# The small experts of one layer: all 32 computed for every node, or one computed for each node after a sort by expert

**Profiler page.** How to read it: one execution, slowest core, us unless ns; L and a number is a source line. 1 busy time by engine, 2 the same in 40 slices (tenths; PEclk the granted TensorE clock), 3 DMA queues, 4 the chain that set the end, 5 groups by cost and what they waited for, 6 DMA issues and landing times. The chain is left out here.

```text
span 8116.4 us, 97816 instructions
## 1 busy us (share of the span) xinstructions
PE 5962.4 (73%) x19831; PEld 3492.1 (43%) x19832; DVE 3623.2 (45%) x8772; ACT 1680.5 (21%) x4350; POOL 3219.4 (40%) x3264
## 2 busy tenths in 40 slices
PE   4768868876678877762993001899986997888599
PEld 0133333343433346652882001555554564333377
DVE  8954444444566666662115001555545002344333
ACT  0010020023267731111220001223232121000133
POOL 1047737740066657742002774455510000377200
PEclk9955566568789977775996555899997998765599
DMA  3023333330000023331551211333310002333200
GB/s 139 0 80 103 102 68 102 103 61 11 13 8 1 1 63 99 95 60 59 186 186 55 55 53 34 90 90 89 89 39 5 16 0 67 120 102 102 59 2 16
DMA packets 345813, 532.72 MB, mean 66 GB/s; under 512 B 125384, under 2 KB 252200, under 8 KB 344632
## 3 DMA queue, kind: packets, MB, share of 16 engines
q0 software_dynamic: 142592, 347.52, 16.1%
q1 hardware_dynamic: 203064, 183.67, 7.4%
HBM read 434.54 MB, written 96.41 MB: 65 GB/s over the span
## 5 line engine op out<-in xcount | busy, mean ns | idle before, releaser
L666 PE MATMUL ps<-work 128*128 128x256 f32 x2688 | 1478.9, 664 | 319.5 <-DMA work<-table,work 170.6
L650 POOL DMA_INDIRECT work<-table,work x896 | 871.4, 973 | 692.3 <-ACT work L641 421.5
L666 PEld LDWEIGHTS ps<-work 128*128 128x128 f32 x2688 | 641.4, 294 | 1156.5 <-DMA work<-table,work 411.8
L686 DVE TENSOR_TENSOR sums<-sums,ps 128x256 f32 x1344 | 565.1, 420 | 982.5 <-PE ps L666 587.0
L603 PE MATMUL ps<-ident,work 128*128 128x128 f32 x650 | 113.0, 337 | 814.0 <-ACT work L592 811.5
L2190 POOL DMA_INDIRECT work<-table,work x448 | 455.3, 1016 | 377.7 <-PE ps L2225 266.4
L650 POOL DMA_INDIRECT work<-table_rel,work x448 | 438.9, 980 | 355.6 <-ACT work L641 220.0
L1591 POOL DMA_INDIRECT wide<-table_gat,work x448 | 479.2, 1070 | 193.1 <-issue 131.8
L1478 POOL DMA_INDIRECT work<-table_max,work x448 | 443.1, 989 | 184.7 <-issue 111.1
L1495 PE MATMUL ps<-wide,work 128*128 128x512 f32 x896 | 490.1, 630 | 0.0
L499 POOL DMA_INDIRECT rec<-work,wide x416 | 403.0, 969 | 130.6 <-issue 126.5
(11 more groups left out here) (431 smaller groups left out, 9614.6 us busy)
## 6 DMA issues: line engine op xcount, KB each, us to landing
wide<-in_L_ffn_W SPq DMA_DIRECT2D x64, 1024.0 KB, 5.6
work<-table,work POOLq DMA_INDIRECT x1344, 2.8
table_rel<-wide SPq DMA_DIRECT2D x20, 1024.0 KB, 4.4
rec<-work POOLq DMA_DIRECT2D x7, 2176.0 KB, 7.0
work<-rec SPq DMA_DIRECT2D x112, 136.0 KB, 2.1
work<-in_edge_attr SPq DMA_DIRECT2D x52, 256.0 KB, 2.9
rows_in<-work POOLq DMA_DIRECT2D x11, 768.0 KB, 10.5
work<-rows_in SPq DMA_DIRECT2D x32, 256.0 KB, 5.6
```

The source lines that it names most:

```text
L650: nc.gpsimd.indirect_dma_start(rows[:, q, :], None, table, bass.IndirectOffsetOnAxis(ap=idx[:, q:q + 1], axis=0)).then_inc(gathered[q], 16)
L666: mm = nc.tensor.matmul(bank(u, s), S[:, q, :], rows[:, q, :], start=True, stop=True)
L686: v.tensor_tensor(at, at, bank(u, s), ALU.add).then_inc(added, 1)
```

**Timings so far.**

| | us |
|---|---|
| median of 3 runs (lowest, highest) | 8116.16 (8109.06, 8118.21) |
| the profiled execution | 8118.56 |
| its span | 8116.4 |
| TensorE matmul busy in the span | 5962.4 (73%) |
| GpSimd busy in the span | 3219.4 (40%) |
| the expert stage's matmuls, first to last | 6303.0 to about 6741 |

**Reference program.**

```python
def _L2_ffn_ref(x, router_w, router_b, W1, b1, W2, b2):   # E = 32, D = 256, H = 64
    xf = x.reshape(-1, D)
    logits = xf @ router_w.T + router_b
    idx = jnp.argmax(logits, axis=-1)
    w1t = jnp.take(W1, idx, axis=0)
    h = jnp.einsum('nd,ndh->nh', xf, w1t) + jnp.take(b1, idx, axis=0)
    h = jax.nn.relu(h)
    w2t = jnp.take(W2, idx, axis=0)
    out = jnp.einsum('nh,nhd->nd', h, w2t) + jnp.take(b2, idx, axis=0)
    out = jax.nn.relu(out)
    return out.reshape(x.shape)
...
x = x + _L2_ffn_ref(_layernorm(x, axis=-1)[None], L2_ffn_router_w, L2_ffn_router_b, ...)[0]
```

**Patch.** The expert stage is replaced. After the router's argmax the nodes are counted by expert on the chip, each expert's rows are padded to whole tiles of 128, which makes at most (3125 + 32 * 127) // 128 = 56 tiles, and the normed rows are scattered to DRAM into that order. A new stage takes the 56 tiles through a software pipeline: load the rows, transpose them, copy the tile's slice of W1 (all weights are resident in SBUF) on GpSimd, two matmuls into the 64 hidden units, relu, one matmul into 256 outputs (the second bias comes in as a row of ones in the hidden tile), relu, store. A last stage gathers the rows back and adds them to the residual. The mask, its table and the transposed one-hots go. `route`, `send_rows`, `expert_of` and `pipeline` are unchanged; `expert_of` loads the tile's expert number from SBUF into a register of the engine that calls it.

```diff
-def fetch_rows(nc, m, picks):
+def fetch_rows(nc, m, picks, shared=True):
     with Stage(nc) as st:
         came, half = st.sems("came", NT), st.sem("half")
@@ -1854,6 +1854,9 @@
             for t in range(NT):
                 dve.wait_ge(came[t], 16 * picks)
                 at = m.X[:, t, :]
+                if not shared:
+                    v.tensor_tensor(at, at, got[0][:, t, :], ALU.add)
+                    continue
                 v.scalar_tensor_tensor(at, got[0][:, t, :], m.gate[:, t, 4:5], at, ALU.mult, ALU.add).then_inc(half, 1)
                 dve.wait_ge(half, t + 1)
                 v.scalar_tensor_tensor(at, got[1][:, t, :], m.gate[:, t, 5:6], at, ALU.mult, ALU.add)
@@ -2401,57 +2404,29 @@
 def one_expert(nc, m, a):
     NE, HD = 32, 64
-    KH = NE * HD // P
-    MASK = float(2.0 ** 100)
+    W = (N + NE * (P - 1)) // P
     layernorm(nc, m, m.X, m.XN)
     turn(nc, m, m.XN, m.XT)
-    w1 = view(m.AF, 0, KD, NE * HD)
-    pick = m.AF[0:NE, KD * NE * HD:KD * NE * HD + KH * P]
-    w2 = m.XN[:].rearrange("p t d -> p (t d)")[:, 0:KH * D].rearrange("p (k d) -> p k d", d=D)
-    chosen = m.WS[0:NE, 0:NP]
-    others = m.WS[0:NE, NP:NP + NP // 2].bitcast(BF16)
-    pickb = m.WS[0:NE, NP + NP // 2:NP + NP // 2 + KH * P // 2].bitcast(BF16)
-    b2 = m.WS[0:NE, 2 * NP:2 * NP + D]
-    b1 = view(m.WS, 2 * NP + D, KH)
-    high = view(m.BB, 0, 4000)
-    with Stage(nc) as st:
-        names = ("loaded", "staged", "made", "dstep", "passed", "turned", "taken", "hot", "picked")
-        loaded, staged, made, dstep, passed, turned, taken, hot, picked = (st.sem(s) for s in names)
+    with Stage(nc) as st:
+        names = ("loaded", "staged", "made", "dstep", "passed")
+        loaded, staged, made, dstep, passed = (st.sem(s) for s in names)
         logits = m.PS[:, 0:2, :].rearrange("p b e -> p (b e)")
-        quads = [range(t, min(t + Q, NT)) for t in range(0, NT, Q)]
-        ring = view(high, 0, U, KD, P)
-        wr = view(high, U * D, KD, NE)
-        br = high[0:1, U * D + 64:U * D + 96]
-        lg, hots = view(high, 1400, NT, NE), view(high, 1400 + NT * NE, NT, NE)
-        o = 1400 + 2 * NT * NE
-        top, whichf = view(high, o, NT, 8), view(high, o + NT * 8, NT, 8)
-        which = view(high, o + 2 * NT * 8, NT, 8).bitcast(U32)
+        ring = view(m.WS, 0, U, KD, P)
+        wr = view(m.WS, U * D, KD, NE)
+        br = m.WS[0:1, U * D + 64:U * D + 96]
+        lg = view(m.WS, 1400, NT, NE)
+        o = 1400 + NT * NE
+        top, whichf = view(m.WS, o, NT, 8), view(m.WS, o + NT * 8, NT, 8)
+        which = view(m.WS, o + 2 * NT * 8, NT, 8).bitcast(U32)
         block = st.block()
         @block.sync
         def _(sp):
             sp.dma_start(wr, a["L2_ffn_router_w"].rearrange("(k p) n -> p k n", p=P)).then_inc(loaded, 16)
             sp.dma_start(br, a["L2_ffn_router_b"].unsqueeze(0)).then_inc(loaded, 16)
-        @block.gpsimd
-        def _(pool):
-            g = nc.gpsimd
-            pv = pick.rearrange("p (k j) -> p k j", k=KH)
-            g.memset(pick, MASK).then_inc(picked, 1)
-            pool.wait_ge(picked, 1)
-            g.affine_select(out=pv, in_=pv, compare_op=ALU.is_ge, fill=0.0, base=0, pattern=[[P, KH], [1, P]],
-                            channel_multiplier=-HD).then_inc(picked, 1)
-            pool.wait_ge(picked, 2)
-            g.affine_select(out=pv, in_=pv, compare_op=ALU.is_ge, fill=0.0, base=HD - 1,
-                            pattern=[[-P, KH], [-1, P]], channel_multiplier=HD).then_inc(picked, 1)
         @block.scalar
         def _(act):
@@ -2473,19 +2448,10 @@
                     for k in range(KD):
                         nc.tensor.matmul(at, ring[:, s, k, :], wr[:, k, :], start=(k == 0), stop=False)
                     nc.tensor.matmul(at, m.ones[0:1, :], br, start=False, stop=True).then_inc(made, 1)
-            pe.wait_ge(hot, 1)
-            for n, tiles in enumerate(quads):
-                if n >= 2:
-                    pe.wait_ge(taken, n - 1)
-                for q, t in enumerate(tiles):
-                    mm = nc.tensor.transpose(m.PS[0:NE, 2 + n % 2, q * P:(q + 1) * P], hots[:, t, :], m.ident[:])
-                mm.then_inc(turned, 1)
         @block.vector
         def _(dve):
             v, c = nc.vector, Chain(dve, dstep)
-            dve.wait_ge(picked, 3)
-            v.tensor_copy(pickb, pick)
             dve.wait_ge(made, U + NT)
             c.step(v.tensor_copy(lg.rearrange("p t e -> p (t e)"), logits[:, 0:NT * NE]))
             dve.sem_inc(passed, 1)
@@ -2497,78 +2463,142 @@
                 ins = v.max_index(which[:, t, :], top[:, t, :], lg[:, t, :])
             c.step(ins)
             c.step(v.tensor_copy(whichf, which))
-            v.tensor_tensor(hots, m.iota[:, 0:NE].unsqueeze(1).to_broadcast([P, NT, NE]),
-                            whichf[:, :, 0:1].to_broadcast([P, NT, NE]), ALU.is_equal).then_inc(hot, 1)
-            for n, tiles in enumerate(quads):
-                dve.wait_ge(turned, n + 1)
-                nodes = slice(tiles[0] * P, (tiles[-1] + 1) * P)
-                at = m.PS[0:NE, 2 + n % 2, 0:len(tiles) * P]
-                v.tensor_copy(chosen[:, nodes], at)
-                v.tensor_scalar(others[:, nodes], at, 1.0, None, ALU.subtract).then_inc(taken, 1)
-    with Stage(nc) as st:
-        loaded, made, active, done, taken, cstaged = (
-            st.sem(s) for s in ("loaded", "made", "active", "done", "taken", "cstaged"))
-        hid = view(m.BB, 0, KH, CB)
-        cring = m.BB[0:NE, KH * CB:KH * CB + U * P].rearrange("p (u n) -> p u n", u=U)
+            v.tensor_copy(m.gate[:, :, 0:1], whichf[:, :, 0:1])
+    route(nc, m, NE, 1, P, W)
+    send_rows(nc, m, 1)
+    with Stage(nc) as st:
+        names = ("turned", "shaped", "copied", "made", "active", "done", "ready", "smalls", "oned",
+                 "biased")
+        turned, shaped, copied, made, active, done, ready, smalls, oned, biased = (st.sem(s) for s in names)
+        R, HY = 8, HD + 1
+        came, stored = st.sems("came", R), st.sems("stored", R)
+        w1 = view(m.BB, 0, NE, KD, HD)
+        w2 = m.BB[0:HY, NE * KD * HD:NE * (KD * HD + D)].rearrange("p (e d) -> p e d", d=D)
+        b1 = m.WS[0:HD, 0:NE]
+        halves = m.WS[0:HD, NE:2 * NE].rearrange("p (s k) -> p s k", s=2)
+        o = 2 * NE
+        w1s = [view(m.WS, o + q * KD * HD, KD, HD) for q in range(2)]
+        o += 2 * KD * HD
+        xs = [view(m.WS, o + q * D, D) for q in range(R)]
+        o += R * D
+        xT = [view(m.WS, o + q * D, KD, P) for q in range(2)]
+        o += 2 * D
+        ys = [view(m.WS, o + q * D, D) for q in range(4)]
+        o += 4 * D
+        hT = [m.WS[0:HY, o + q * P:o + (q + 1) * P] for q in range(2)]
+        rin = m.rows_in[0:W * P].rearrange("(w p) d -> w p d", p=P)
+        rout = m.rows_out[0:W * P].rearrange("(w p) d -> w p d", p=P)
         block = st.block()
         @block.sync
         def _(sp):
+            w1d = a["L2_ffn_W1"].rearrange("e (k p) h -> k p e h", p=P)
             for k in range(KD):
-                sp.dma_start(w1[:, k, :].rearrange("p (e h) -> p e h", e=NE),
-                             a["L2_ffn_W1"].rearrange("e (k p) h -> k p e h", p=P)[k]).then_inc(loaded, 16)
-            sp.dma_start(w2, a["L2_ffn_W2"].rearrange("e h d -> (e h) d").rearrange("(k p) d -> p k d", p=P)
-                         ).then_inc(loaded, 16)
-            sp.dma_start(b1, a["L2_ffn_b1"]).then_inc(loaded, 16)
-            sp.dma_start(b2, a["L2_ffn_b2"]).then_inc(loaded, 16)
+                sp.dma_start(w1[:, :, k, :], w1d[k]).then_inc(smalls, 16)
+            sp.dma_start(w2[0:HD], a["L2_ffn_W2"].rearrange("e h d -> h e d")).then_inc(smalls, 16)
+            sp.dma_start(w2[HD:HY], a["L2_ffn_b2"].unsqueeze(0)).then_inc(smalls, 16)
+            for s in range(2):
+                sp.dma_start(halves[:, s, :], a["L2_ffn_b1"][s * HD:(s + 1) * HD, :]).then_inc(smalls, 16)
+            def load(d, u, r):
+                sp.wait_ge(turned, d + 1)
+                sp.dma_start(xs[u], rin[bass.ds(d, 1)].rearrange("o p d -> (o p) d")).then_inc(came[u], 16)
+            def store(d, u, r):
+                sp.wait_ge(ready, d + 3)
+                sp.dma_start(rout[bass.ds(d, 1)].rearrange("o p d -> (o p) d"), ys[u % 4]).then_inc(stored[u], 16)
+            pipeline(sp, R, (0, store), (8, load), total=W)
+            for u in range(R):
+                sp.wait_ge(stored[u], 16 * (W // R + (1 if u > 3 else 0)))
+        @block.gpsimd
+        def _(pool):
+            pool.sem_inc(copied, 1)
+            pool.wait_ge(smalls, 96)
+            def weights(d, u, r):
+                e = expert_of(nc, pool, m, d, NE)
+                pool.wait_ge(made, d + 1)
+                pool.wait_ge(copied, d + 1)
+                nc.gpsimd.tensor_copy(w1s[u % 2].rearrange("p k h -> p (k h)"),
+                                      w1[:, bass.ds(e, 1)].rearrange("p o k h -> p (o k h)")).then_inc(copied, 1)
```

(87 more changed lines are left out.)

**Estimate beforehand.** Stages stand one behind another and TensorE bounds the old one: 21 + 41 + 27 + 125 + 41 = 255 us replace 468, a gain of 213 less a few for relations. Predicted 7905 us, range 7860 to 7970.

**After the run.** The kernel now needs 2.4% less time.

The changed kernel takes 7917.76 us (median of 4 executions, 7916.35 to 7920.24), the kernel before 8116.57 (4 executions): 198.8 us less, a ratio of 0.9757 with a 95% interval of 0.9742 to 0.9773. The profiled execution has a span of 7916.2 us.

A forecast was written before the change was run, and what follows sets the result against it.

The forecast's parts named there:

- The main cause: Old expert stage: TensorE bounds it, busy throughout its 438 us at a granted clock of 0.99.
- What goes: Old stage: 21 us of weight loading, 438 us of TensorE work, some 9 us of one-hot transpositions, 468 us in all.
- The sort: Before the scatter: a VectorE chain, twice the elements and 32 experts for 8, 21 us against the earlier layer's 12.
- The scatter: After the sort: 25 scatters issued at 0.97 us with 0.30 between, 32 us; with draining and barrier about 41.
- the gather: Last stage: 25 gathers at 0.95 plus 0.30, 31 us, and about 10 for barrier, landing and last addition.
- Loading: Weight load ahead of the tiles: 27 us in place of 21, as W2 lands on only 64 partitions.
- A tile: Expert stage: 2.2 us for each of 56 tiles, 125 us with pipeline filling; the uncertain term, width 1.5 to 3.3.
- a fall of the clock: TensorE in the tiles: about 1.2 us of work, up to twice that if waits lower the clock.
- Register loads and semaphores: In each tile: they come on top of TensorE's work and SyncE's issues; no separate size given.
- The strongest way to the other side: Tiles: buffers of two make each a serial chain, 6.5 us, 56 take 364, kernel 8142 us; chance of slower 0.03.
- Relations: Layer after the experts: starts on a cold TensorE and takes a few us of the gain.

**Why the prediction was right, and the term that missed.**

The prediction was 7905 us, a gain of 213 of which a few were to be lost again, with a range of 7860 to 7970; 7917.8 was measured, a gain of 199 (8116.6 before). The main cause is the one it named: the kernel before ran all 32 experts for every node, and TensorE was busy for all of the 438 us of that stage at a granted clock of 0.99. The changed kernel runs one expert for each node, in 56 tiles of 2.63 us, 147 us of steady work and 151.5 with both ends. That is 286 us less, of which sort, scatter, longer load and gather give 89 us back. Leaving the masks alone out of the old kernel brought 71 us (8112.9 to 8042.0), so the larger part is the experts' own matmuls and not the masks.

Step by step:

- **What goes was to be 468 us.** The trace has 467.
- **The sort was to take 21 us, scaled from the earlier layer's 12.** It took 21.9.
- **The scatter was to take 41 us, of which 32 are issues.** It took 36.1, and the gather 33.5 where 41 was said. The issues were right (25 at 0.97 and 0.95 us, 0.30 between); barrier and landing were put too high, by 12 us in the two together.
- **Loading was to rise from 21 to 27 us because W2 lands on 64 partitions.** It took 26.2. W2 came at 348 GB/s before and at 190 after, in the stretches below of the kernel before and then of the changed one (the last number of a line is GB/s); for its 2 MB that makes 6 us and 11, 5 more, the size of the rise. But the agreement is in part luck: the changed kernel also loads the rows of its first eight tiles there, 1 MB in the last 4 us or so, which the prediction didn't name, and the gaps ahead of the transfers and behind them happened to be shorter (about 2 us in all, against 5).

```profile
6296.00:6299.00 3.00, 0.00 (x0) 0.00 (x0) 0.00 (x0) 0.00 (x0) 0.00 (x0) 0.50 1.10 348
```

```profile
6348.00:6351.00 3.00, 0.00 (x0) 0.00 (x0) 0.00 (x0) 0.00 (x0) 0.00 (x0) 0.50 1.16 190
```

The Trainium skill, page "SBUF — State Buffer", section "Door 1: The DMA port swizzle", says that a DMA's rate hangs on how many of the SBUF ports its partitions reach, and that partitions 0 to 63 reach half of them; the two rates, one 0.55 of the other, agree with it.

- **A tile was to take 2.2 us, 125 us in all with the ends.** This term was mis-sized: it is 2.63 us and 151.5. The prediction put TensorE's own work at 1.2 us, twice that at the lower clock, and took a value between the two. The runs show that in steady tiles it is one or the other: the granted clock is 0.50 from the first tile to the last, at 2.63 us, and with 126 matmuls on constants put ahead of the tiles, which keep TensorE at work until the weights have landed, it is 1.0 in all tiles, at 1.43 us, and the kernel takes 7857.3 us. It had also put a fall of the clock down to the waits within a tile. They don't cause it: TensorE came to the tiles at 0.50 already, as it stood all through the load of the weights, and a clock that was up stayed up through the same waits. So the tiles took 26 us more than was said because the clock was at the lower level in all of them; at the higher they would have taken some 40 us less than was said (an estimate, 56 * 1.43 and 4 for the ends). The 12 us that scatter and gather stayed under their estimate made good a part of the 26, and that the two errors have opposite signs is luck.
- **Register loads and semaphores were to come on top.** TensorE's lookup of the expert cost nothing: without it a tile still took 2.63 us. What does come on top are pauses at the waits for semaphores, where the next weight load begins 0.33 us after the one before it has ended at the lower clock and 0.17 at the higher. By the distances of the matmuls' starts (0.21 us where nothing is waited for, 0.11 at the higher clock, and twice that for 256 columns) they make some 0.5 of the 2.63 us and some 0.3 of the 1.43 (an estimate; no run took the waits or the weight loads away, so which of the two makes the pauses stays open).
- **The strongest way to the other side was a serial chain through the buffers of two, 6.5 us a tile.** Nothing of it is in the trace: ScalarE and GpSimd waited 126 and 123 us for TensorE, and TensorE for another engine 0.2 us in all the tiles.
- **Relations, the layer that follows, was to lose a few us to a cold TensorE.** It did not: from the end of this layer to the end of the kernel it took 1372 us against 1375. Relations begins with a layernorm and a transposition, in which the granted clock was 0.59 before and 0.57 after, so there was no warm start to lose.

**What to carry to other kernels.**

Doing only the work that is needed pays when the stage is bounded by that work, and its price can be read beforehand from a stage that already does the same moves. The work that is left has pauses around it, though, and then TensorE's clock becomes a term of the sum with two values: ask what the engine does just before the stage, since here that alone is 67 us (1.20 us in each of 56 tiles). Keeping it busy with matmuls on constants until the operands have landed cost nothing on the path here (with 105 of them the kernel took 7915.9 us, without 7917.8); stopping 3 us early threw the gain away.

**What the runs showed of the hardware.**

The same work has two steady states. Begun at a granted clock of 0.50 (1.2 GHz), the tiles stay there for all of their 147 us, though TensorE is recorded as busy 20.00 us out of 20; begun at 1.0 (2.4 GHz), they stay at 1.0, busy 48.96 us out of 50, 1.43 us a tile for 2.63. The work of another stage climbed by itself: the kernel before began its experts cold too, after 21 us in which TensorE did nothing, and stood at 1.0 after 7 us, as these two stretches show (the third number from the end is the granted clock).

```profile
6303.00:6310.00 7.00, 7.00 (x14) 3.47 (x14) 0.00 (x0) 1.05 (x2) 0.00 (x0) 0.54 0.00 0
6310.00:6320.00 10.00, 10.00 (x35) 5.06 (x34) 0.00 (x0) 3.50 (x7) 0.00 (x0) 1.00 0.01 2
```

Two matmuls of 448 columns more in each tile lift the new stage's tiles in the same way, 6 to 7 us after the first one began, and with them the kernel took 7877.1 us, 41 us less than without, or 49 if each is set against the kernel before that was timed beside it. After a stretch of matmuls on constants that had brought the clock to 1.0, a pause of 3.3 us ahead of the tiles was enough to begin in the lower state (7915.9 us); without that pause the kernel took 7857.3. A pause of 2.8 us did the same in the run that had the matmuls ahead of the tiles and in them: the granted clock was 0.63 in the 2 us around the first tile's start and 0.52 in the next 2.

The Trainium skill, page "TensorE: Matmul & The Clock Gate", section "Why this matters for your kernels", says that a long enough pause between bursts of matmuls sends the clock to its lower level. The trace of the run whose added matmuls ended 3.3 us early agrees with it: a granted clock of 0.98 in the pause and of 0.50 in the 2 us behind it.

A busy share of 100% in the records therefore says nothing of the clock. What of a tile's work decides that it can hold the clock and can't raise it was not tried. It also stays open why one of four executions without TensorE's lookup took 7860.7 us and the others 7911 to 7921. Its mean granted clock, 0.759 against 0.751 to 0.754, fits tiles at the higher level, so the state in which the tiles begin may not be the same in every execution; no run shows that.
